# Exact rows of a recurrent layer: fewer copies on ScalarE, splits on GpSimd, another first order on VectorE

**Trace summary.** How to read it: one execution, slowest core, us unless ns; L and a number is a source line. 1 busy time by engine, 2 the same in 40 slices (tenths; PEclk the granted TensorE clock), 3 DMA queues, 4 the chain that set the end, 5 groups by cost and what they waited for, 6 DMA issues and landing times.

```text
span 74.9 us, 1874 instructions; the slowest of 8 cores (73.7 to 74.9 us)
## 1 busy us (share of the span) xinstructions
PE 68.3 (91%) x560; PEld 57.6 (77%) x560; DVE 57.8 (77%) x236; ACT 54.3 (72%) x225; POOL 9.5 (13%) x20
## 2 busy tenths in 40 slices
PE   5969699999999988999999999999899999999930
PEld 5955376578788748999999999999669888667800
DVE  0025989999999998998888899999962699988320
ACT  0728589999999999999999999999613594340000
POOL 6329302000000000000000000000006960000000
PEclk9999999999999999999999999999999999999998
DMA  0664930000000000000000000000000000000022
GB/s 0 166 205 70 343 129 9 4 4 0 0 0 0 9 0 0 0 0 4 0 0 9 4 0 0 0 0 0 9 0 4 0 0 0 0 0 0 0 77 72
DMA packets 1198, 2.10 MB, mean 28 GB/s; under 512 B 268, under 2 KB 1060, under 8 KB 1188
## 3 DMA queue, kind: packets, MB, share of 16 engines
q1 hardware_dynamic: 900, 1.74, 7.5%
q10 hardware_dynamic: 288, 0.24, 1.0%
HBM read 1.71 MB, written 0.26 MB: 26 GB/s over the span
## 4 chain that ended last, share of the span: by engine, by line
PE 59%; DVE 20%; issue 8%; DMA 6%; ACT 3%; DVEq 0%; ACTq 0%
PE bank L300 38%; PE bank L451 9%; DVE state_round L714 6%; DVE reset_round L706 6%; DMA w_in_sb<-w_in 6%; DVE update L710 6%; PE bank L508 5%; PE bank L502 3%; PE bank L495 1%; PE bank L467 1%; DVE x L719 1%; PE bank L361 1%; ACT cand L588 1%; DVE out_sb L824 1%; ACT cand L600 1%
## 5 line engine op out<-in xcount | busy, mean ns | idle before, releaser
L300 PE MATMUL bank<-state_full,w_rec_sb 128*128 128x128 f32 x112 | 18.9, 292 | 0.3 <-DVE state_full L714 0.2
L710 DVE SCALAR_TENSOR_TENSOR update<-z_gate,cand 128x128 f32<-128x128 f32 x60 | 16.9, 281 | 1.3 <-ACT cand L588 0.9
L600 ACT ACTIVATE cand<-bank 128x128 f32<-128x128 f32 x56 | 16.4, 294 | 1.1 <-PE bank L300 1.1
L597 ACT ACTIVATE z_gate<-bank 128x128 f32<-128x128 f32 x56 | 16.3, 291 | 0.0
L300 PEld LDWEIGHTS bank<-state_full,w_rec_sb 128*128 128x128 f32 x112 | 14.7, 190 | 1.1 <-ACT bank L610 0.3
L610 ACT ACTIVATE bank<-bank,bias_sum 128x256 f32<-128x256 f32 x28 | 12.7, 454 | 0.0
L714 DVE TENSOR_TENSOR_SCAN state_round<-z_gate,update 128x129 f16<-128x129 f32 x28 | 11.9, 424 | 0.1
L300 PE MATMUL bank<-state_round,w_rec_round 128*128 128x128 f16 x56 | 11.7, 220 | 0.3
L300 PE MATMUL bank<-reset_full,w_rec_sb 128*128 128x128 f32 x56 | 11.6, 288 | 0.4 <-ACT cand L600 0.4
L714 DVE TENSOR_TENSOR_SCAN state_full<-z_gate,update 128x129 f32<-128x129 f32 x28 | 11.7, 419 | 0.0
L300 PE MATMUL bank<-x_round,w_in_round 128*128 128x256 f16 x42 | 11.0, 280 | 0.6 <-ACT w_in_round L580 0.6
(11 more groups left out here) (95 smaller groups left out, 99.6 us busy)
## 6 DMA issues: line engine op xcount, KB each, us to landing
moe_w<-w_moe SPq DMA_DIRECT2D x1, 968.0 KB
x_sb<-x_t SPq DMA_DIRECT2D x2, 128.0 KB, 4.1
out_t<-out_sb SPq DMA_DIRECT2D x2, 128.0 KB, 2.9
w_in_sb<-w_in ACTq DMA_DIRECT2D x1, 195.0 KB, 4.2
w_rec_sb<-w_rec SPq DMA_DIRECT2D x1, 192.0 KB, 4.2
small_sb<-small ACTq DMA_DIRECT2D x1, 34.5 KB, 4.4
sel_sb<-selectors SPq DMA_DIRECT2D x1, 24.0 KB
```

The source lines that it names most:

```text
L300: return pe.matmul(dst, lhs, rhs, start=start, stop=stop, skip_group_check=True)
L597: return act.activation(z_gate[:, b:b + count, 1:SLOT], by_row(bank_of(Z, b, count)), ACT.Sigmoid)
L600: return act.activation(row_tokens(cand, b, count), bank_of(H, b, count), ACT.Tanh)
L710: return dve.scalar_tensor_tensor(out=update[:, b:b + count, 1:SLOT], in0=z_gate[:, b:b + count, 1:SLOT], scalar=1.0, in1=by_row(row_token ...
```

**Old kernel.**

| what | value |
|---|---|
| time, median of 3 runs (lowest to highest) | 76.75 us (76.47 to 77.0) |
| the profiled execution's own time | 76.73 us |
| its span, slowest core (all cores) | 74.9 us (73.7 to 74.9) |
| TensorE busy | 68.3 us, 91% |
| VectorE busy | 57.8 us, 77% |
| ScalarE busy | 54.3 us, 72% |
| GpSimd busy | 9.5 us, 13% |
| chain that ended last, by engine | PE 59%, DVE 20%, issue 8%, DMA 6%, ACT 3% |

**Reference program.**

```python
def step(H, xs):
    xz, xr, xh = xs
    Z = jax.nn.sigmoid(xz + H @ Whz.T + bhz)
    R = jax.nn.sigmoid(xr + H @ Whr.T + bhr)
    H_tilda = jnp.tanh(xh + R * H @ Whh.T + bhh)
    H_new = Z * H + (1.0 - Z) * H_tilda
    Y = H_new @ Whq.T + bhq
    return (H_new, Y)
...
x = x + recurrence(x, cond)
x = x + experts(x, cond)   # shared expert, 8 routed experts, the best 2 taken
```

**Modification.**

- VectorE's first items: the updates of rows 0 and 1 come ahead of their scans, likewise those of rows 2 and 3, with the resets of items 4 and 5 between.
- Exact H: both halves of the matmul go to one PSUM bank, ScalarE copies each row once, with the bias, into a new float32 tensor `cand_full` (4 copies in place of 8), and GpSimd splits this into high and low parts by halves. The matmuls that subtracted the high part, and the negative identity, are gone.
- Exact R and Z: R now lies in bank 7 and Z in bank 6, the latter after H has been copied out. Their matmuls are issued at items 8, 10, ... 22 ahead of the candidate's matmul; before, they were issued at items 12, 14, ... 26 behind it. The refills read them from PSUM as before.

```diff
--- before.py
+++ after.py
@@ -45,10 +45,9 @@
 TOLERANCE = 2.0 ** -16
 
 
-KEEP_HIGH = {B + CB + b: b for b in range(B)}
-KEEP_REST = {2 * B + CB * c: c for c in range(CHUNKS)}
-KEEP_LOW = {item + B: b for item, b in KEEP_HIGH.items()}
-KEEP_EXACT = {3 * B + CB * (gate * B + b): (gate, b) for gate in (R, Z) for b in range(B)}
+EXACT_CAND = {B + 2 * c: c for c in range(CHUNKS)}
+KEEP_CAND = {B + 3 + 2 * b: b for b in range(B)}
+EXACT_GATE = {2 * B + 2 * (gate * B + b): (gate, b) for gate in (R, Z) for b in range(B)}
 
 
 WARM_UP, WARM_WAIT, WARM_TURN = 72, 6, 10
@@ -100,7 +99,6 @@
         ones_round = sb("ones_round", [P, CN], F16)
         sel_sb = sb("sel_sb", [3 * E, PAIRS, P], BF16)
         ident_round = sb("ident_round", [P, P], F32R)
-        ident_minus = sb("ident_minus", [P, P], F32R)
         ident_bf = sb("ident_bf", [P, P], BF16)
         bias_sum = sb("bias_sum", [P, GATES])
         zeros = sb("zeros", [P, 1])
@@ -108,6 +106,7 @@
         cond_router = sb("cond_router", [P, B, E])
         table_out = sb("table_out", [P, 2])
 
+        cand_full = sb("cand_full", [P, N])
         in_high = sb("in_high", [P, N], F32R)
         in_low = sb("in_low", [P, N], F32R)
 
@@ -159,9 +158,7 @@
 
         banks = [ctx.enter_context(nc.psum_tensor(f"bank{n}", [P, 512], F32)) for n in range(8)]
         gate_bank = [[banks[gate * CHUNKS + c][:, 0:CN] for c in range(CHUNKS)] for gate in range(GATES)]
-        kept = {R: banks[6], Z: banks[7]}
-        in_ps = {gate: [kept[gate][:, c * CN:(c + 1) * CN] for c in range(CHUNKS)] for gate in kept}
-        cand_in = [banks[6], banks[7]]
+        exact_in = {R: banks[7], Z: banks[6], H: banks[6]}
 
         shared_ps = [[banks[0], banks[2]], [banks[3], banks[5]]]
         routed_ps = [[banks[4], banks[1]], [banks[4], banks[1]]]
@@ -179,7 +176,8 @@
         zeroed, bias_ready, cond_ready = sem("zeroed"), sem("bias_ready"), sem("cond_ready")
         x_rounded, w_in_z_rounded, w_in_h_rounded, w_in_r_rounded = sem("x_rounded"), sem("w_in_z_rounded"), sem("w_in_h_rounded"), sem("w_in_r_rounded")
         ones_filled, ident_made, diagonal_ready, w_rec_r_rounded, w_rec_z_rounded, w_rec_h_rounded, ident_rounded = sem("ones_filled"), sem("ident_made"), sem("diagonal_ready"), sem("w_rec_r_rounded"), sem("w_rec_z_rounded"), sem("w_rec_h_rounded"), sem("ident_rounded")
-        first_done, cand_in_done, cand_high, cand_rest, cand_low, kept_done = sem("first_done"), sem("cand_in_done"), sem("cand_high"), sem("cand_rest"), sem("cand_low"), sem("kept_done")
+        first_done, exact_cand_done, cand_kept, cand_high, cand_low = sem("first_done"), sem("exact_cand_done"), sem("cand_kept"), sem("cand_high"), sem("cand_low")
+        exact_gate_done = sem("exact_gate_done")
         r_seeded, z_seeded = sem("r_seeded"), sem("z_seeded")
         r_pre, z_pre, h_pre = sem("r_pre"), sem("z_pre"), sem("h_pre")
         r_done, z_done, cand_done = sem("r_done"), sem("z_done"), sem("cand_done")
@@ -358,20 +356,13 @@
 
             def exact_cand_input(c):
 
-                pe.matmul(cand_in[c][:, 0:CN], gate_cols(w_in_sb, H), tokens(x_sb, c), start=True, stop=True).then_inc(cand_in_done, 1)
-
-            def subtract_high(c):
-
-                pe.wait_ge(cand_high, (c + 1) * CB)
-                if c == 0:
-                    pe.wait_ge(ident_rounded, 2)
-                add(cand_in[c][:, 0:CN], ident_minus[:, :], tokens(in_high, c)).then_inc(cand_rest, 1)
+                pe.matmul(tokens(exact_in[H], c), gate_cols(w_in_sb, H), tokens(x_sb, c), start=True, stop=True).then_inc(exact_cand_done, 1)
 
             def exact_gate_input(gate, b):
 
-                if b == 0:
-                    pe.wait_ge(cand_low, CB if gate == R else B)
-                pe.matmul(row_tokens(kept[gate], b), gate_cols(w_in_sb, gate), row_tokens(x_sb, b), start=True, stop=True).then_inc(kept_done, 1)
+                if gate == Z and b == 0:
+                    pe.wait_ge(cand_kept, B)
+                pe.matmul(row_tokens(exact_in[gate], b), gate_cols(w_in_sb, gate), row_tokens(x_sb, b), start=True, stop=True).then_inc(exact_gate_done, 1)
 
             def seed_gate(gate, item):
 
@@ -386,7 +377,8 @@
                     return
                 pe.wait_ge(cand_done, item + 1)
                 if full:
-                    pe.wait_ge(cand_low, (chunk_of(item) + 1) * CB)
+                    pe.wait_ge(ident_rounded, 1)
+                    pe.wait_ge(cand_low, chunk_of(item) + 1)
                     seed_exact_cand(chunk_of(item))
                 else:
                     seed(H, chunk_of(item))
@@ -429,20 +421,16 @@
                     gate_of_item(Z, item)
                 if closes_chunk(item - 3) and item > B + 2:
                     seed_cand(item - 3, True)
+                if item in EXACT_GATE:
+                    exact_gate_input(*EXACT_GATE[item])
                 if item > B:
                     cand_of_item(item - 1)
                 if closes_chunk(item - 2) and item > B + 2:
                     seed_cand(item - 2, False)
-                if item == B:
-                    exact_cand_input(0)
                 if item == B + 1:
                     first_biases(1)
-                if item == B + 2:
-                    exact_cand_input(1)
-                if item in KEEP_REST:
-                    subtract_high(KEEP_REST[item])
-                if item in KEEP_EXACT:
-                    exact_gate_input(*KEEP_EXACT[item])
+                if item in EXACT_CAND:
+                    exact_cand_input(EXACT_CAND[item])
 
             def weights(col, width=P):
                 return moe_w[:, col:col + width]
@@ -605,17 +593,14 @@
 
                     act.wait_ge(r_done if gate == R else z_done, swept(item) if gate == R else item + 1)
                     if item < FULL_ITEM:
-                        act.wait_ge(kept_done, (gate + 1) * B)
+                        act.wait_ge(exact_gate_done, (gate + 1) * B)
                     c = chunk_of(item)
-                    act.activation(gate_bank[gate][c], in_ps[gate][c], ACT.Identity, bias=bias_of(gate)).then_inc(r_seeded if gate == R else z_seeded, 1)
-
-            def keep_cand(b, dst, low):
-
-                if low:
-                    act.wait_ge(cand_rest, b // CB + 1)
-                else:
-                    act.wait_ge(cand_in_done, b // CB + 1)
-                act.activation(row_tokens(dst, b), row_tokens(cand_in[b // CB], b % CB), ACT.Identity, bias=bias_of(H)).then_inc(cand_low if low else cand_high, 1)
+                    act.activation(gate_bank[gate][c], tokens(exact_in[gate], c), ACT.Identity, bias=bias_of(gate)).then_inc(r_seeded if gate == R else z_seeded, 1)
+
+            def keep_cand(b):
+
+                act.wait_ge(exact_cand_done, CHUNKS)
+                act.activation(row_tokens(cand_full, b), row_tokens(exact_in[H], b), ACT.Identity, bias=bias_of(H)).then_inc(cand_kept, 1)
 
             act.wait_ge(w_in_loaded, 16)
             round_to(w_in_round[:, Z * P:H * P], w_in_sb[:, Z * P:H * P]).then_inc(w_in_z_rounded, 1)
@@ -633,10 +618,8 @@
                 if item < ITEMS:
                     act.wait_ge(r_pre, swept(item))
                     r_gate(item % B, r_of(item)).then_inc(r_done, 1)
-                    if item in KEEP_HIGH:
-                        keep_cand(KEEP_HIGH[item], in_high, False)
-                    if item in KEEP_LOW:
-                        keep_cand(KEEP_LOW[item], in_low, True)
+                    if item in KEEP_CAND:
+                        keep_cand(KEEP_CAND[item])
                     act.wait_ge(z_pre, swept(item))
                     z_gates(item % B).then_inc(z_done, 1)
 
@@ -880,15 +863,15 @@
                 scan_states(item % B, state_after(item)).then_inc(state_done, 1)
 
             weigh_of(0)
+            weigh_of(1)
             scan_of(0)
-            weigh_of(1)
             scan_of(1)
             weigh_of(2)
+            weigh_of(3)
+            reset_of_item(B)
             scan_of(2)
-            reset_of_item(B)
-            weigh_of(3)
+            reset_of_item(B + 1)
             scan_of(3)
-            reset_of_item(B + 1)
             for item in range(B + 2, ITEMS + 2):
                 if item == ITEMS + 1:
 
@@ -922,7 +905,6 @@
             pool.wait_ge(ones_filled, 1)
             pool.affine_select(ident_bf[:, :], ones[:, :], [[-1, P]], ALU.is_equal, 0.0, base=0, channel_multiplier=1).then_inc(ident_made, 1)
             pool.wait_ge(ident_made, 1)
-            pool.tensor_scalar(ident_minus[:, :], ident_bf[:, :], -1.0, None, ALU.mult).then_inc(ident_rounded, 1)
             pool.tensor_copy(ident_round[:, :], ident_bf[:, :]).then_inc(ident_rounded, 1)
 
             pool.wait_ge(w_in_loaded, 16)
@@ -934,6 +916,12 @@
             pool.tensor_copy(w_rec_round[:, 0:Z * P], w_rec_sb[:, 0:Z * P]).then_inc(w_rec_r_rounded, 1)
             pool.tensor_copy(w_rec_round[:, Z * P:H * P], w_rec_sb[:, Z * P:H * P]).then_inc(w_rec_z_rounded, 1)
```

(6 more changed lines are left out.)

**Effect.** The kernel now needs 0.51% more time.

| | before | changed |
|---|---|---|
| median time, 20 runs each | 76.64 us | 77.12 us |
| spans of the profiled cores, median | 74.3 us | 74.8 us |
| VectorE busy, slowest core | 57.8 us | 58.4 us |
| ScalarE busy | 54.3 us | 54.0 us |
| GpSimd busy | 9.5 us | 11.8 us |

The ratio is 1.0051, 95% interval [1.0028, 1.0074]: the changed kernel is a little slower, by some 0.39 us. The ratio uses fast runs alone, while some profiled executions, the changed kernel's with 78.31 us among them, were slow through one or two late cores. In the changed kernel's profile core 5 is the slowest with 76.6 us; its first items were late (its first update starts at 7.29 us, on core 0 at 5.88 us). What follows is therefore read on core 0, or as a median of the eight cores.

The account below looks back on a forecast made before the run. In the rounded sweeps the chain of waits was taken to lie on VectorE, with ScalarE's copies setting the slow pace. Terms: 0.7 + 0.35 - 0.1 = about 0.95 us gained, giving 75.8 us, between 75.1 and 76.6.

Parts of the forecast that it names:

- The splits go to GpSimd, which has little to do there, at no price: Rounded sweeps: GpSimd, with little to do there, takes the splits of exact H; no cost in the sum.
- this way to the slower side: GpSimd's four wide passes slow VectorE by a third for 4 us, matmuls stretch the loop: about 77.3 us; over 1% slower 0.06.
- ScalarE sets the slow pace of 0.76 us; half the copies bring 0.6 to 0.7 us: Rounded sweeps, exact H copies: 0.69 us pace from the start, 8 items times 0.07 is 0.6 us, perhaps 0.1 more.
- The first order brings 0.3 to 0.4 us: Start of the rounded sweeps: two updates side by side remove VectorE's idle issue time, 0.3 to 0.4 us before the first reset.
- The gate matmuls ahead of the candidate cost 0.1 us: Rounded sweeps, TensorE: exact R and Z matmuls earlier and ahead of the candidate's matmul can cost some 0.1 us.
- The float32 sweeps merely start earlier or later: Exact sweeps after the rounded ones: bound by TensorE, they merely start earlier.

**Why the prediction was wrong, and what the time consists of.**

The kernel was forecast at 75.8 us, between 75.1 and 76.6, and took 77.12 us against 76.64 before. The main cause: the change gave GpSimd subtractions and casts that read SBUF, and VectorE, which is on the critical path and reads two SBUF tensors in each update, reset and scan, was held by them. Per core, two scans took 0.95 us in place of 0.42 and two updates 0.38 and 0.35 in place of 0.27. The same subtraction added to the kernel before held an update and a scan there too (0.57 us in place of 0.28, 0.95 in place of 0.42), and memsets in its place, which read nothing, held none. With both kinds of GpSimd instruction left out, the stretch from the first update to the first float32 reset fell from 22.81 to 21.67 us. All terms, as medians of that stretch over eight cores in one execution of each kernel:

| step | stretch | difference |
|---|---|---|
| kernel before | 22.45 us | |
| VectorE's first order | 21.86 us | -0.59 |
| four ScalarE copies for eight, no subtracting matmuls | 21.64 us | -0.22 |
| gate matmuls ahead of the candidates | 21.67 us | +0.03 |
| GpSimd's two casts, and two memsets | 21.73 us | +0.06 |
| subtractions in place of the memsets: the changed kernel | 22.81 us | +1.08 |

Point by point:

- **The splits go to GpSimd, which has little to do there, at no price.** This step failed. It looked at GpSimd's busy share (13%) and not at what it shares with VectorE. Subtractions and casts cost 1.14 us, more than the 0.95 us of the whole forecast gain. The prediction did name this way to the slower side, with about 77.3 us, near what came, but as updates and scans slowed by a third over 4 us, and it gave slower by over 1% a chance of only 0.06. In fact few instructions were held, the scans by 0.53 us each while the subtraction ran for 0.78. The trace before held a hint, on other cores than the slowest: on core 5 (and 1, 4 and 7) a scan beside GpSimd's casts of the recurrent weights took 0.56 to 0.58 us where the next took 0.43. It was no more than a hint, as that next scan and the update between them overlap a cast as well and lost little. In the timelines of VectorE and GpSimd on that core:

```profile
6.17 0.58 DVE L714 TENSOR_TENSOR_SCAN state_round<-z_gate,update 128x129 f16<-128x129 f32 x1
6.67 0.30 DVE L710 SCALAR_TENSOR_TENSOR update<-z_gate,cand 128x128 f32<-128x128 f32 x1
7.01 0.43 DVE L714 TENSOR_TENSOR_SCAN state_round<-z_gate,update 128x129 f16<-128x129 f32 x1
```

```profile
6.18 0.28 POOL L934 CAST w_rec_round<-w_rec_sb 128x128 f16<-128x128 f32 x1
6.41 0.42 POOL L935 CAST w_rec_round<-w_rec_sb 128x128 f16<-128x128 f32 x1
6.78 0.34 POOL L936 CAST w_rec_round<-w_rec_sb 128x128 f16<-128x128 f32 x1
```

- **ScalarE sets the slow pace of 0.76 us; half the copies bring 0.6 to 0.7 us.** The direction holds, the size does not: 0.22 us. With half the copies, no splits and the gate matmuls behind the candidates, core 0 has resets 0.65, 0.71 and 0.65 us apart, and then 0.83, 0.67 and 0.85 us. The forecast took VectorE to set the pace as soon as half the copies were gone. But ScalarE, copies included, still holds the chain of waits there from 9.16 to 12.88 us; just after, ahead of the step of 0.85 us, a float32 gate matmul (line 365) holds it for 0.28 us:

```profile
12.27 0.26 ACT in_high L604
12.53 0.17 ACT z_gate L586
12.70 0.18 ACT cand L589
12.88 0.05 issue
12.92 0.23 PE bank L298
13.15 0.28 PE bank L365 x2
```

How the missing 0.4 us divides between ScalarE and these matmuls was not measured.

- **The first order brings 0.3 to 0.4 us.** It brought 0.59 us in the stretch; with it alone the kernel took 76.36 us against 76.59. The forecast stopped at the first reset (0.41 us) and left out that the next items also move (0.19 us between items 6 and 8).
- **The gate matmuls ahead of the candidate cost 0.1 us.** Without the stalls they cost 0.03 us, beside them 0.29: with the splits in place, moving them back shortened the stretch from 22.81 to 22.52 us. The two costs are not additive. They part at items 12 to 16: moving the matmuls back shortened these four items by 0.10 us beside the stalls and lengthened them by 0.16 us without; from item 16 on it did nearly the same either way. That a stall hides the cost of a matmul issued just after it is argued from these numbers, not shown by itself.
- **The float32 sweeps merely start earlier or later.** Right: items 32 to 40, 40 to 48 and 48 to 59 took 7.18, 7.32 and 9.85 us in every kernel, to 0.02 us.

**What to carry to other kernels.**

Work moved to an idle engine is free only if that engine shares nothing with the busy one: before giving GpSimd anything that reads SBUF, look for VectorE instructions with two SBUF inputs on the critical path, and price each overlap at up to the length of the GpSimd instruction (here 0.53 us for one of 0.78). Look at all cores of the trace before for an instruction that is longer than its kin; a median or the slowest core alone can hide it. And keep the parts of a bundle apart: here a first order worth 0.59 us vanished behind a split that cost 1.14 us.

**What the runs showed of the hardware that was not expected.**

- A GpSimd subtraction of 128x256 float32 (0.78 us) held a VectorE scan for 0.53 us; one added to the kernel before held an update for 0.29 us. A GpSimd memset of the same tile (0.31 us) held nothing. The Trainium skill ("Perfetto Trace Analysis", "Optimizing Scalar/DVE Operations", on offloading elementwise work to GpSimd) warns that GpSimd and VectorE share an SBUF read port. The traces here agree with that warning, with 0.53 us as the price of one instruction.
- In the chain of waits such a stall stands as "issue", 0.54 us, and in busy time as work: that of VectorE on the slowest core rose from 57.8 to 58.4 us with the same 236 instructions. Only the length of the single instruction gives it away.
